# Two graph layers on eight cores: x's first rows issued first and in halves, and the bridge between the layers reordered (residual by an identity product, broadcasts in a row, late sums on two engines)

## The chip, the cores and the metric

One Trainium2 chip; the kernel runs as one program on its 8 cores, a batch element to each, with nothing exchanged between them. The metric is device microseconds of the slowest core, lower is better.

## The reference, cut to what matters

`x` is 8 x 2048 x 256 and `adj` 2048 x 2048, in float32 and int32. Each layer is wrapped in a pre-norm residual:

```python
h = maximum(layernorm(x), 0);  x = x + layer0(h, adj, ...)   # 4 heads of 64, keys in chunks of 256
h = maximum(layernorm(x), 0);  x = x + layer1(h, adj, W, a)  # graph attention, 4 heads of 64

# layer 0: q, k, v projections; for each chunk j of 256 keys a softmax of its own
scores = clip(q @ k_j.T / 8, -10, 10);  scores = where(mask_j == 0, -10, scores)
ctx    = sum over j of softmax(scores) @ v_j
out    = layernorm(ctx @ Wo.T + bo + h) * gamma + beta
# layer 1: Wh = h @ W; e = leaky_relu(ei + ej), masked by adj; softmax over keys; elu(att @ Wh)
```

## The kernel before, in words

Everything is written out by hand in one stream per engine (SyncE for transfers, TensorE, VectorE, ScalarE, GpSimd, called POOL in the rows) with counting semaphores between them. Nothing is scheduled for it: what stands first in an engine's code runs first, and an instruction that waits holds up all behind it.

*Start.* x comes in four blocks of 512 rows (`load_x`, 512 KB each, into `xt`, which lies in the buffer the trace calls `ex`), behind the identity and ahead of the weights `wkT`, `wvT`, `wqT`, `woT`. For each block VectorE takes the moments of its four tiles (`moments_x`), POOL raises the variance to -1/2 (`root_x`), ScalarE and, for tiles 2 and 3 of block 0, VectorE make the normalised `hs` (`make_h`, `H_BY_VECTOR`), TensorE transposes it (`turn_h`) and projects k, v and q. VectorE scales `wqT` before its share of `hs`. A dozen transposes of the identity (`keep_busy`) run on TensorE as soon as the first moments are there.

*Layer 0* then runs over 8 iterations (`it`: 4 blocks of 512 queries, 2 pairs of heads) of 8 key chunks (`c`). A chunk's numerator is `num`, its denominators are one row each; the reciprocal is broadcast to a bank by a matmul with a selection matrix, VectorE multiplies it into `num` (`scale`), and the chunks are summed into `ctx` on POOL (`add`).

*The bridge* is what lies between the last iteration's matmuls and the first product of layer 1. In it the last iteration's reciprocal is taken (L854), its last four chunks (`HC` = 4 to 7) are broadcast (`last_broadcast`) through two banks in turn, scaled and added (on POOL up to chunk 3, on VectorE the rest, `add_late` and L862). `last_y` multiplies the two `ctx` by `woT` into four banks of `ps_s`. Then, for the last block (`n = NI - 1`) and in halves `hv` of two tiles, `add_residual_h` adds the residual `hb` (which stands in `mask_log`'s memory) into `y_last`, `statistics(0, ...)` and POOL's `root` give the moments, `centre` and `norm_and_x` make x1, `statistics(1, ...)` and `root` give the next layer's moments, ScalarE makes h2, TensorE transposes it (`turn_h2`) and projects it (`project_wh`). Block 2 (`n = NI - 2`) is still on its way through the same steps, and `sum_values` adds up projected values in between. In the trace `ps_d` is `bank`, `ps_p` is `side_bank`, h2T is `ex`, and POOL's L1114 and L1120 add the output bias and the shifted beta to the last block's `hb` and `xin`.

## Time and profile before

| | |
|---|---|
| time, median of 3 runs | 614.25 us (613.27 to 615.74) |
| the profiled execution, its own time | 618.28 us |
| its span on the slowest core | 616.1 us (cores 606.3 to 616.1) |
| TensorE matmul busy | 571.0 us, 93% |
| VectorE busy | 507.2 us, 82% |
| ScalarE busy | 322.4 us, 52% |
| POOL busy | 284.8 us, 46% |

The span runs from the first to the last instruction of one core; the execution's own time has some 2 us around it. Busy shares are means over the whole span. The start takes about 47 us, layer 0 to about 392, the bridge to about 427, layer 1 the rest. All instants in the text are us from the span's start.

### The profile page before, as it was taken

The page shows a single profiled execution, that of the slowest core. Times are in us where ns is not written, and L with a number is a line of the kernel's source. Part 1 is how long each engine was busy: PE and PEld are TensorE (multiplying, and loading weights), DVE is VectorE, ACT ScalarE, POOL GpSimd, SP SyncE. Part 2 cuts the span into 40 slices and gives each one's busy share as a digit, 9 for nine tenths or more (in the row PEclk, how much of TensorE's full clock was granted, in tenths as well). Part 3 has the DMA queues.
Part 4 walks back from the last instruction along what each step waited for, and adds up shares of the span by engine and source line. Part 5 has one row for each costly group of instructions (what it writes and reads, how often), then busy time and mean ns, then how long its engine had stood idle before and what let it go on. Part 6 is the DMA issues. An engine that isn't in the chain of part 4 may idle for free. (4 is left out here: it accounts for less than half of the span.)

```text
span 616.1 us, 10335 instructions; the slowest of 8 cores (606.3 to 616.1 us)
## 1 busy us (share of the span) xinstructions
PE 571.0 (93%) x3854; PEld 213.9 (35%) x3854; DVE 507.2 (82%) x659; ACT 322.4 (52%) x563; POOL 284.8 (46%) x188
## 2 busy tenths in 40 slices
PE   3999999899899997999999999787999999999975
PEld 2662223223233233333233333364333333323311
DVE  4549988888998898667995577794999999999994
ACT  2546877567684766764867666326991201201201
POOL 1204456777688887567888669920000200200201
PEclk9999999989999999899999999999999999999998
DMA  7831333223230024210012000311620011020011
...
DMA packets 34682, 35.46 MB, mean 58 GB/s; under 512 B 8888, under 2 KB 25144, under 8 KB 34632
## 3 DMA queue, kind: packets, MB, share of 16 engines
...
## 5 line engine op out<-in xcount | busy, mean ns | idle before, releaser
L1093 POOL TENSOR_TENSOR pair_sum<-ex 128x1024 f32<-128x1024 f32 x63 | 152.3, 2418 | 109.4 <-ACT ex L921 109.4
L690 DVE SCALAR_TENSOR_TENSOR ex<-ps_s,mask_log 128x1024 f32<-128x1024 f32 x128 | 155.0, 1218 | 42.4 <-PE ps_s L439 41.9
L921 ACT ACTIVATE ex<-ex 128x1024 f32<-128x1024 f32 x128 | 135.4, 1058 | 78.1 <-DVE ex L690 77.8
L439 PE MATMUL ps_s<-qT,kT 64*128 64x512 f32 x512 | 143.4, 630 | 12.4 <-DVE ex L690 12.1
L448 PE MATMUL ps_n<-ex,vt 128*32 128x512 f32 x1024 | 125.4, 608 | 0.0
L1307 PE MATMUL ps_n<-pr,hT 128*32 128x512 f32 x1024 | 122.4, 594 | 1.7 <-DVE pr L1386 1.0
L1386 DVE SCALAR_TENSOR_TENSOR pr<-rho,tau,m 128x1024 f32<-128x1024 f32 x96 | 120.8, 1325 | 0.0
L1569 POOL TENSOR_TENSOR fill<-whall,einv 128x512 f32<-128x512 f32 x8 | 14.0, 1764 | 168.7 <-DVE einv L1410 168.7
L439 PEld LDWEIGHTS ps_s<-qT,kT 64*128 64x128 f32 x512 | 51.3, 188 | 78.0 <-DVE ex L690 37.6
L1320 PE MATMUL ps_d<-pr,vrep 128*32 128x512 f32 x480 | 62.3, 593 | 4.5 <-DVE pr L1386 4.5
L1106 POOL TENSOR_TENSOR ctx<-ctx,num 128x512 f32<-128x512 f32 x44 | 59.1, 1343 | 0.3
L1307 PEld LDWEIGHTS ps_n<-pr,hT 128*32 128x32 f32 x1024 | 33.6, 110 | 72.2 <-issue 58.9
L448 PEld LDWEIGHTS ps_n<-ex,vt 128*32 128x32 f32 x1024 | 27.0, 110 | 88.6 <-issue 83.6
L929 ACT COPY num<-ps_n 128x512 f32<-128x512 f32 x64 | 37.3, 583 | 24.0 <-PE ps_n L448 20.4
L466 PE MATMUL ps_r<-rec,sel 64*128 64x512 f32 x57 | 43.8, 768 | 0.9 <-DMA rec<-rec_t 0.9
L712 DVE TENSOR_TENSOR num<-ps_r,num 128x512 f32<-128x512 f32 x59 | 39.4, 667 | 3.0 <-PE ps_r L466 1.7
L1386 DVE SCALAR_TENSOR_TENSOR pr<-pair_sum,tau,m 128x1024 f32<-128x1024 f32 (+1 forms) x34 | 38.7, 1212 | 1.4 <-PEq L276 0.9
L941 ACT ACTIVATE mask_log<-mask_log,minus_lim 128x1024 int8<-128x1024 int8 x32 | 36.3, 1141 | 3.6 <-DVE mask_log L669 3.6
L669 DVE TENSOR_SCALAR mask_log<-adjt 128x1024 int8<-128x1024 int32 x32 | 31.0, 968 | 3.1 <-DMA adjt<-in_adjT 3.1
L460 PE MATMUL bank<-pair_sum,onehot 128*32 128x512 f32 x252 | 33.3, 592 | 0.0
L670 DVE TENSOR_SCALAR m<-adjt 128x1024 int8<-128x1024 int32 x32 | 31.6, 987 | 0.0
L1320 PEld LDWEIGHTS ps_d<-pr,vrep 128*32 128x32 f32 x480 | 15.9, 110 | 41.1 <-issue 26.8
...
## 6 DMA issues: line engine op xcount, KB each, us to landing
...
kT<-s_er SPq DMA_DIRECT2D x1, 2048.0 KB, 10.2
...
```

Of the source, the lines that this page charges most:

```text
L439: mm = pe.matmul(ps_s[:, t, h, :], kT[half(h), it % 2, jt * P:(jt + 1) * P], qT[half(h), it % 2, :], start=True, stop=True)
L448: mm = pe.matmul(ps_n[e:e + QUARTER, :], vt[:, it % 2, c * TPC + t, e:e + QUARTER], ex[:, (it * NC + c) % EXS, t, e // DH, :], start=(t == ...
L466: pe.matmul(dst, sel[:, g % 2 * 2 + g % HC // 2, :], rec[:, g // HC % 2, :], start=True, stop=True).then_inc(spread, 1)
L690: dve.scalar_tensor_tensor(out=ex[:, g % EXS, t, :, :], in0=ps_s[:, t, :, :], scalar=-LIM, in1=mask_log[:, it // KC % 2, c * TPC + t, :].u ...
L712: dve.tensor_tensor(num_slot(it, c), src, num_slot(it, c), ALU.mult).then_inc(scaled, 1)
L921: nc.scalar.activation(e, e, ACT.Exp).then_inc(probs, 1)
L929: nc.scalar.copy(num_slot(it, c), ps_n[:, :]).then_inc(num_saved, 1)
L1093: nc.gpsimd.tensor_tensor(pair_sum[:, g % PSS], ex[:, g % EXS, 0], ex[:, g % EXS, 1], ALU.add).then_inc(summed, 1)
L1106: nc.gpsimd.tensor_tensor(dst, dst, num_slot(it, c), ALU.add).then_inc(added, 1)
L1307: mm = pe.matmul(ps_n[e:e + QUARTER, t % 2, a, :], vq(jt, t % KC * PH + hh)[:, o:o + QUARTER], pr[:, step % PRS, hh, part(a)], start=(jt = ...
L1320: mm = pe.matmul(ps_d[q:q + 32, t % 2, :], factor(jt, t % KC * PH + hh), pr[:, step % PRS, hh, part(a)], start=(jt == 0), stop=(jt == NT - ...
L1386: dve.scalar_tensor_tensor(out=pr[:, step % PRS, hh, i], in0=rho[t][:, hh, i], scalar=tau[:, jt, h:h + 1], in1=m01[:, jt, first + i.start: ...
```

## The change

The first 512 rows of x are issued ahead of the identity and in two halves of 256 rows, each with its own semaphore; moments, roots and the first transposes work on each half, and ten warming transposes stand where twelve did. In the bridge the last block's residual `hb` is put into the output product's banks by a matmul with the identity (`start_y`), so `add_residual_h` is no longer called for it and `statistics` and `centre` read PSUM; the four broadcasts stand in a row behind it, through three banks; POOL adds chunks 4 and 5 behind its shift, VectorE adds 6 and 7 to each other and then to `ctx`; and the second half's first statistics stand ahead of the first half's normalisation. The projection of block 2's tiles and the warming products are moved around these.

```diff
+    def late_bank(c):
+        return (ps_r, ps_p, ps_n, ps_r)[c - HC]
...
+            for k in range(2):
+                sp.dma_start(xt[:, 2 * k:2 * k + 2, :], d["x"][2 * k * P:2 * (k + 1) * P, :].rearrange(
+                    "(t p) f -> p t f", p=P)).then_inc(x0_in[k], 16)
             sp.dma_start(ident[:, :], d["ident"]).then_inc(ident_in, 16)
-            load_x(0)
...
+                if b == 0:
+                    for lo in (0, 2):
+                        if lo:
+                            pe.wait_ge(h_by_vector, 2 * len(H_BY_VECTOR))
+                        else:
+                            pe.wait_ge(h_made, TI - len(H_BY_VECTOR))
+                        for kc in range(KC):
+                            for t in range(lo, lo + 2):
+                                mm = pe.transpose(ps_s[:, 0, kc, t * P:(t + 1) * P], hs[:, 0, t, kc * P:(kc + 1) * P], ident[:, :])
+                            if lo:
+                                mm.then_inc(h_turned, 1)
+                    return
...
+            def start_y(t):
+
+                if t == 0:
+                    pe.wait_ge(hb_made, NI)
+                pe.matmul(bank[t][:, 0:F], ident[:, :], hb_of(NI - 1)[:, t, :], start=True, stop=False)
+
             def last_y(p):
 
                 pe.wait_ge(added, (2 * NI - 1) * (NC - 1))
                 if p:
-                    pe.wait_ge(late, NC // 2)
-                else:
-
-                    pe.wait_ge(wh_saved, 2 * (TI * (NI - 2) + 1))
-                    pe.wait_ge(turn_saved, 2 * (NI - 2) + 1)
+                    pe.wait_ge(late, 2)
                 for t in range(TI):
                     mm = pe.matmul(bank[t][:, 0:F], ctx_of(2 * (NI - 1) + p)[:, t * P:(t + 1) * P], woT[:, p, :],
...
-            keep_busy(pe, held, ps_r, 12)
+            keep_busy(pe, held, ps_r, 10)
...
-                    pe.wait_ge(num_saved, NIT0 * NC)
-                if c >= HC + 2:
-                    pe.wait_ge(scaled, (NIT0 - 1) * NC + c - 1)
-                dst = tail_banks[c % len(tail_banks)]
-                pe.matmul(dst[:, :], sel_rows[:, c - HC, :], den[:, :], start=True, stop=True).then_inc(spread, 1)
+                    pe.wait_ge(turn_saved, 2 * (NI - 2) + 1)
+                if c == HC + 2:
+                    pe.wait_ge(wh_saved, 2 * (TI * (NI - 2) + 1))
+                if c == HC + 3:
+                    pe.wait_ge(scaled, (NIT0 - 1) * NC + HC + 1)
+                pe.matmul(late_bank(c)[:, :], sel_rows[:, c - HC, :], den[:, :], start=True, stop=True).then_inc(spread, 1)
 
             n = NI - 2
-            pe.wait_ge(scaled, (NIT0 - 1) * NC + 1)
-            keep_busy(pe, held, ps_r, 16)
-            last_broadcast(HC)
-            last_broadcast(HC + 1)
             pe.wait_ge(scaled, (NIT0 - 1) * NC + HC)
-            turn_h2(n, 0, bank[0])
-            last_broadcast(HC + 2)
-            project_wh(n, 0, bank[2])
-            last_broadcast(HC + 3)
-            project_wh(n, 1, ps_d)
-
+            keep_busy(pe, held, ps_r, 6)
+            pe.wait_ge(*emptied(side_uses[-1]))
+            turn_h2(n, 0, ps_p)
+            keep_busy(pe, held, ps_r, 6)
+            pe.wait_ge(num_saved, NIT0 * NC)
+            project_wh(n, 0, ps_n)
+            for t in range(TI):
+                start_y(t)
+            for c in range(HC, NC):
+                last_broadcast(c)
             last_y(0)
             last_y(1)
 
+            pe.wait_ge(scaled, NIT0 * NC)
+            project_wh(n, 1, ps_n)
             pe.wait_ge(ones_set, 1)
-            pe.wait_ge(wh_saved, 2 * (TI * n + 2))
             sum_values(pe, held, range(0, TI))
-            pe.wait_ge(*emptied(side_uses[-1]))
             turn_h2(n, 1, ps_p)
             sum_values(pe, held, range(TI, 2 * TI))
-            pe.wait_ge(scaled, NIT0 * NC)
-            for t in (2, 3):
-                project_wh(n, t, tail_banks[t % 2])
+            project_wh(n, 2, ps_r)
+            pe.wait_ge(wh_saved, 2 * (TI * n + 2))
+            project_wh(n, 3, ps_n)
...
-            pe.wait_ge(y_made, 2 * n + 1)
+            pe.wait_ge(centred, 2)
             turn_h2(n, 0, bank[0])
             turn_er(n - 1, ps_p)
-            pe.wait_ge(y_made, 2 * n + 2)
+            pe.wait_ge(centred, 4)
...
+                in_bank = i == 0 and n == NI - 1
+                dve.wait_ge(*((x1_made, done + 1) if i else (y_proj, done + 1) if in_bank else (y_made, done + 1)))
                 if n:
                     dve.wait_ge(l_nb[i], done - 1)
                 for k in range(2):
-                    dve.bn_stats(st[:, o + k, :], y_of(n)[:, hv * 2 + k, :]).then_inc(l_stat[i], 1)
+                    dve.bn_stats(st[:, o + k, :], ps_s[:, hv, k, 0:F] if in_bank else y_of(n)[:, hv * 2 + k, :]).then_inc(l_stat[i], 1)
...
+            def add_late():
+
+                last = NIT0 - 1
+                dve.wait_ge(scaled, NIT0 * NC)
+                pair = num_slot(last, NC - 2)
+                dve.tensor_tensor(pair, pair, num_slot(last, NC - 1), ALU.add).then_inc(late, 1)
+                dve.wait_ge(added, last * (NC - 1) + NC - 3)
+                dve.wait_ge(late, 1)
+                dve.tensor_tensor(ctx_of(last), ctx_of(last), pair, ALU.add).then_inc(late, 1)
...
-                scale(last, c, tail_banks[c % len(tail_banks)][:, :])
-                if c > NC // 2:
-                    add_late(last, c, num_slot(last, c - 1))
-
-            dve.wait_ge(added, last * (NC - 1) + NC // 2 - 1)
-            dve.wait_ge(late, NC // 2 - 1)
-            dve.tensor_tensor(ctx_of(last), ctx_of(last), num_slot(last, NC - 1), ALU.add).then_inc(late, 1)
+                scale(last, c, late_bank(c)[:, :])
+            add_late()
             add_x(n - 1, 1)
             statistics(1, n - 1, 1)
-            add_residual_h(n, 0, ps_s[:, 0, :, 0:F])
             statistics(0, n, 0)
             centre(n, 0)
-            add_residual_h(n, 1, ps_s[:, 1, :, 0:F])
+            statistics(0, n, 1)
             norm_and_x(n, 0)
             statistics(1, n, 0)
-            statistics(0, n, 1)
...
-            save_turn(n, 0, bank[0])
-            save_wh(n, 0, bank[2])
-            save_wh(n, 1, ps_d)
+            save_turn(n, 0, ps_p)
+            save_wh(n, 0, ps_n)
             make_h2(n, 1)
+            save_wh(n, 1, ps_n)
...
+            root_x(0, 2, 0)
+            root_x(2, TI, 1)
+            for b in range(1, NI):
+                root_x(b * TI, (b + 1) * TI, b + 1)
...
+            for c in range(NC // 2, NC - 2):
+                add(NIT0 - 1, c)
```

On TensorE, from the warming products in the bridge on (`ident` the identity, `den_rows` the reciprocals, `adjt` the selection matrices, `waug` the projection of layer 1, `mask_log` the residual `hb`). Before:

```order
L69 MATMUL ps_r<-ident 128x128 [waits a_scaled]
L69 MATMUL ps_r<-ident 128x128 x15
L601 MATMUL ps_r<-den_rows,adjt 128x512 [waits a_inv,a_rows]
L601 MATMUL ps_n<-den_rows,adjt 128x512 [waits a_nsave]
L497 MATMUL ps_s<-ident,hb 128x128 [waits a_h2,a_scaled]
L497 MATMUL ps_s<-ident,hb 128x128 x3
L601 MATMUL ps_r<-den_rows,adjt 128x512 [waits a_scaled]
L504 MATMUL ps_s<-waug,ex 128x264 [waits a_ts]
L504 MATMUL ps_s<-waug,ex 128x264
L601 MATMUL ps_n<-den_rows,adjt 128x512 [waits a_scaled]
L504 MATMUL bank<-waug,ex 128x264 [waits a_ts]
L504 MATMUL bank<-waug,ex 128x264
```

and now, from the transposes behind the first six warming products on:

```order
L513 MATMUL side_bank<-ident,hb 128x128 [waits a_h2,a_ers]
L513 MATMUL side_bank<-ident,hb 128x128 x3
L69 MATMUL ps_r<-ident 128x128 x6
L520 MATMUL ps_n<-waug,ex 128x264 [waits a_ts,a_nsave]
L520 MATMUL ps_n<-waug,ex 128x264
L496 MATMUL ps_s<-mask_log,ident 128x256 [waits a_hb]
L496 MATMUL ps_s<-mask_log,ident 128x256 x3
L618 MATMUL ps_r<-den_rows,adjt 128x512 [waits a_inv,a_rows]
L618 MATMUL side_bank<-den_rows,adjt 128x512 [waits a_ts]
L618 MATMUL ps_n<-den_rows,adjt 128x512 [waits a_whs]
L618 MATMUL ps_r<-den_rows,adjt 128x512 [waits a_scaled]
L504 MATMUL ps_s<-woT,ctx 128x256 [waits a_added]
```

The first broadcast (L601, now L618) stood ahead of block 2's transposes and now stands behind them, behind a projection and behind four identity products; the four broadcasts, which had other work between them, follow each other.

On POOL, from the last block's bias on (`a_hbr` and `a_bo` are its waits). Before:

```order
L1114 TENSOR_TENSOR mask_log<-mask_log,bv 128x1024 [waits a_hbr,a_bo]
L1103 TENSOR_TENSOR ctx<-num 128x512 [waits a_yp,a_scaled]
L1106 TENSOR_TENSOR ctx<-ctx,num 128x512 [waits a_added,a_scaled] x2
L1120 TENSOR_TENSOR mask_log<-mask_log,beta 128x1024 [waits a_hbr,a_bl]
L1148 TENSOR_TENSOR ln<-mv,minus_half 128x2 [waits a_h2,a_lv1]
L1150 TENSOR_TENSOR ln<-mv,ln 128x2 [waits a_lr1]
```

and now:

```order
L1126 TENSOR_TENSOR mask_log<-mask_log,bv 128x1024 [waits a_hbr,a_bo]
L1115 TENSOR_TENSOR ctx<-num 128x512 [waits a_yp,a_scaled]
L1118 TENSOR_TENSOR ctx<-ctx,num 128x512 [waits a_added,a_scaled] x2
L1132 TENSOR_TENSOR mask_log<-mask_log,beta 128x1024 [waits a_hbr,a_bl]
L1118 TENSOR_TENSOR ctx<-ctx,num 128x512 [waits a_added,a_scaled] x2
L1160 TENSOR_TENSOR ln<-mv,minus_half 128x2 [waits a_h2,a_lv1]
L1162 TENSOR_TENSOR ln<-mv,ln 128x2 [waits a_lr1]
```

Two additions into `ctx` (L1118, chunks 4 and 5) have come in behind the shift and ahead of block 2's root.

On VectorE, from the last block's centring of its first half on (`ps_s` the output product's banks). Before:

```order
L755 SCALAR_TENSOR_TENSOR y_last<-y_last,mv,gamma 128x256 [waits a_lv0]
L755 SCALAR_TENSOR_TENSOR y_last<-y_last,mv,gamma 128x256
L726 TENSOR_TENSOR y_last<-ps_s,mask_log 128x512 [waits a_hb,a_yp]
L764 SCALAR_TENSOR_TENSOR y_last<-y_last,ln,mask_log 128x256 [waits a_centred,a_xb,a_lr0]
L764 SCALAR_TENSOR_TENSOR y_last<-y_last,ln,mask_log 128x256
L736 BN_STATS st<-y_last 128x6 [waits a_lb1,a_x1m]
L736 BN_STATS st<-y_last 128x6
L739 BN_AGGR mv<-st 128x2 [waits a_ls1]
L739 BN_AGGR mv<-st 128x2
L742 TENSOR_SCALAR mv<-mv 128x2 [waits a_la1]
L743 TENSOR_SCALAR mv<-mv 128x2
```

and now:

```order
L770 SCALAR_TENSOR_TENSOR y_last<-ps_s,mv,gamma 128x256 [waits a_lv0]
L770 SCALAR_TENSOR_TENSOR y_last<-ps_s,mv,gamma 128x256
L751 BN_STATS st<-ps_s 128x6 [waits a_lb0,a_yp]
L751 BN_STATS st<-ps_s 128x6
L754 BN_AGGR mv<-st 128x2 [waits a_ls0]
L754 BN_AGGR mv<-st 128x2
L757 TENSOR_SCALAR mv<-mv 128x2 [waits a_la0]
L758 TENSOR_SCALAR mv<-mv 128x2
L779 SCALAR_TENSOR_TENSOR y_last<-y_last,ln,mask_log 128x256 [waits a_centred,a_xb,a_lr0]
L779 SCALAR_TENSOR_TENSOR y_last<-y_last,ln,mask_log 128x256
L751 BN_STATS st<-y_last 128x6 [waits a_lb1,a_x1m]
```

The second half's addition of the residual (L726) is gone, and its statistics (L751 and what follows, reading `ps_s`) stand ahead of the first half's normalisation (L764, now L779).

## Rows read from the trace of the kernel before

**Rows 1.** The chain that ended last: engine shares (page), longest piece in time.
```profile
DVE 26%; issue 2%; PE 1%; ACT 1%; DVEq 0%; ACTq 0%
...
428.64 27.43 DVE pr L1386 x24
```

**Rows 2.** Timeline, core 5: start, length (us), engine, line, operation, tiles, count.
```profile
9.80 2.42 PEld L69 LDWEIGHTS ps_r<-ident 128*128 128x128 f32 x12 [9.80 <-issue]
...
10.24 0.43 DVE L791 TENSOR_SCALAR wqT<-wqT 128x512 f32<-128x512 f32 x1 [0.55 <-DMA wqT<-in_wqT]
...
11.22 0.73 DVE L794 TENSOR_SCALAR ex<-ex,hnorm 128x256 f32<-128x256 f32 x2 [0.56 <-POOL hnorm L1139]
...
12.87 1.41 DVE L653 BATCH_NORM_STATS2 st<-ex 128x6 f32<-128x256 f32 x4 [0.38 <-DMA ex<-in_x]
...
14.49 2.53 PE L413 MATMUL ps_n<-hT,y 128*128 128x512 f32 x4
...
18.49 0.88 PEld L403 LDWEIGHTS ps_s<-ident,ex 128*128 128x128 f32 x8 [0.58 <-ACT ex L901]
```

**Rows 3.** Timelines of core 1 (first two rows) and core 7 (third).
```profile
9.10 1.41 DVE L653 BATCH_NORM_STATS2 st<-ex 128x6 f32<-128x256 f32 x4 [6.37 <-DMA ex<-in_x]
...
14.13 1.40 DVE L653 BATCH_NORM_STATS2 st<-ex 128x6 f32<-128x256 f32 x4
...
14.54 3.75 PE L413 MATMUL ps_n<-hT,y 128*128 128x512 f32 x4
```

**Rows 4.** Timeline of the bridge up to the last sum, core 5.
```profile
391.98 1.73 PEld L69 LDWEIGHTS ps_r<-ident 128*128 128x128 f32 x16 [0.84 <-DVE num L712]
...
392.51 1.09 ACT L971 ACTIVATE hb<-y,ln 128x256 f32<-128x256 f32 x2 [1.09 <-POOL ln L1150]
...
392.68 3.35 DVE L854 RECIPROCAL den_rows<-bank 128x512 f32<-128x512 f32 x1
...
396.15 2.68 POOL L1106 TENSOR_TENSOR ctx<-ctx,num 128x512 f32<-128x512 f32 x2
...
396.18 1.10 PE L601 MATMUL ps_r<-den_rows,adjt 128*128 128x512 f32 x2 [2.23 <-DVE den_rows L854]
...
397.31 0.69 DVE L712 TENSOR_TENSOR num<-ps_r,num 128x512 f32<-128x512 f32 x1 [1.28 <-PE ps_r L601]
...
398.60 0.58 ACT L983 COPY ex<-ps_s 128x512 f32<-128x512 f32 x1 [5.00 <-PE ps_s L497]
...
398.79 2.34 POOL L1120 TENSOR_TENSOR mask_log<-mask_log,beta 128x1024 f32<-128x1024 f32 x1
...
398.89 2.79 DVE L773 TENSOR_TENSOR num<-num 128x512 f32<-128x512 f32 x1
...
401.76 1.71 PEld L488 LDWEIGHTS ps_s<-woT,ctx 128*128 128x128 f32 x8
...
404.44 0.69 DVE L862 TENSOR_TENSOR ctx<-ctx,num 128x512 f32<-128x512 f32 x1
...
405.28 1.97 PE L488 MATMUL ps_s<-woT,ctx 128*128 128x256 f32 x8 [1.41 <-DVE ctx L862]
```

**Rows 5.** Timeline at 388 us: an addition on VectorE, one on POOL.
```profile
388.41 1.51 DVE L749 TENSOR_TENSOR y<-y,xin 128x512 f32<-128x512 f32 x1
...
389.33 1.73 POOL L1106 TENSOR_TENSOR ctx<-ctx,num 128x512 f32<-128x512 f32 x1
```

**Rows 6.** Timeline of the bridge behind the last sum, core 5.
```profile
410.49 0.87 DVE L764 SCALAR_TENSOR_TENSOR y_last<-y_last,ln,mask_log 128x256 f32<-128x256 f32 x2
...
412.61 0.74 DVE L736 BATCH_NORM_STATS2 st<-y_last 128x6 f32<-128x256 f32 x2
...
412.78 0.70 POOL L1148 TENSOR_TENSOR ln<-mv,minus_half 128x2 f32<-128x2 f32 x1 [2.71 <-DVE mv L743]
...
414.99 0.88 DVE L764 SCALAR_TENSOR_TENSOR y_last<-y_last,ln,mask_log 128x256 f32<-128x256 f32 x2
...
419.44 0.42 PEld L497 LDWEIGHTS ps_s<-ident,mask_log 128*128 128x128 f32 x4 [0.41 <-ACT mask_log L971]
```

51 lines of the change are left out of this document (19 added, 32 removed).

## The prediction

> **What bounds the kernel now.** I first read the page's shares and its chain of work that ended last, to see which engine has no slack behind the change. VectorE alone makes 26% of the span in that chain, and in order of time it is the layer's products `pr`, in pieces as long as 27.43 us without a pause from 428.64 us on [rows 1], so that a microsecond won or lost before the first of them arrives whole at the end. That answers for everything after the bridge between the layers. Then I read the timeline in order of time in the two stretches that the diff touches: the first 20 us on the slowest core (core 5) and, for contrast, on cores 1 and 7, and the bridge from 390 to 424 us. In each I asked which engine each waiting row names.
>
> At the start, what matters is not the first block of x but the second. TensorE's transposes of block 1 start at 18.49 us, 5.6 us after VectorE began block 1's statistics at 12.87, and that start itself had waited 0.38 us for the transfer of x [rows 2]. From the transposes on TensorE runs matmul behind matmul to the layer's first scores. On core 1 the first block came later (9.10 us) and the statistics of block 1 started at 14.13 with no wait named [rows 3]: there the first block does set the pace. So the cores are of two kinds, and the change acts on one.
>
> In the bridge, the chain is: reciprocal of the sums, 392.68 to 396.03; broadcasts on TensorE; scaling and adding on VectorE; the last sum into `ctx` at 404.44; the last half of the output product at 405.28; statistics and normalisation; the last block's second transposes at 419.44 [rows 4, 6]. Within it the addition that began at 398.89 took 2.79 us, where a scaling of the same shape that reads PSUM took 0.69 [rows 4]. POOL ran its shift by beta over just that stretch (398.79, 2.34 us). The same pair stands at 388.41: an addition of two SBUF tiles took 1.51 us, and POOL's next one 1.73 us [rows 5], against 1.34 (2.68 for two, [rows 4]). VectorE additions with both inputs in SBUF and POOL's operations thus go one after the other: VectorE finished at 401.68, 0.55 us after POOL's end at 401.13, and at 389.92, 0.59 after POOL's next start at 389.33, and that next one was 0.39 us longer for it.
>
> **The change, part by part: the start.** The first 512 KB of x are issued ahead of the identity, in two halves. The weights and blocks 1 to 3 then stand one issue later, about 0.4 us. The first moments come earlier, by something between 0.4 us (one issue) and some 2.5 (a bare estimate: half the bytes of a transfer that let core 1 start at 9.10, with nothing ahead of them). But VectorE next waits for `wqT`, which it got at 10.24 us [rows 2], and which will come no earlier. Only after scaling it (0.43) does it make tiles 2 and 3 of `hs`: 10.7 in place of 11.22. It is 0.5 us free earlier and then waits for block 1, whose landing has the same bytes ahead of it. On cores like 5 I therefore take 0, with ends of -0.3 and +0.5 (the issue). On cores like 1 the gain is up to 14.13 - 12.87 = 1.3 us; I take 1. Which kind the slowest core is, is open; I give core 1's kind three in eight (a choice), so -0.4 us.
>
> TensorE's part: its 12 warming transposes took 2.42 us, 0.20 each, where 16 in the bridge took 1.73, 0.11 each [rows 2, 4]. So it starts at the lower of its two rates, though the granted clock reads full there. After the change ten of them start up to 2.5 us earlier, then four real transposes, then a pause of about 2 us for tiles 2 and 3. On core 7 the four k records behind them lasted 3.75 us against 2.53 on core 5 [rows 2, 3]: the lower rate reached into the projection. This costs 1.2 us per such group, which core 5 can cover: its projection was over before its transposes at 18.49, and now starts about 0.5 earlier. I price it at nothing and keep +1.4 as the end.
>
> **The bridge.** TensorE: the gate moves from the second scaled slot to the fourth, and the six warming products behind it (0.65 us) are over about when h2 is ready, 393.60. Transposes follow (four of the warming products' size with their drain, some 0.65, so 394.3), ScalarE's copy 0.58 to 394.9, six more warming products hidden meanwhile, the projection from 394.97. That one takes 0.88 to issue (four records of 264 columns, 0.22 each at the pace of `last_y`'s eight of 256 in 1.71, [rows 4]), so to 395.85. Then four identity products, as long as `last_y`'s half, 1.71: to 397.56. They stand ahead of the first broadcast, which started at 396.18: **1.4 us later**. Four broadcasts then run in a row at 0.86 each (two records of 512 columns at the same pace). With the 1.13 us from start to scaling (396.18 to 397.31), the four scalings start at about 398.7, 399.5, 400.3 and 401.2. The last ends at 401.9. The additions between them are gone from VectorE; two stand on POOL behind its shift.
>
> POOL: the shift ends at 401.13 (398.79 + 2.34), then adds slots 4 and 5, at 1.34 each. VectorE's pair sum is ready at 401.93. By the rows' rule it waits for the first, ends at 402.45 + 0.55 = 403.0, and POOL's second, lengthened to 1.73, ends at 404.2. The last sum starts at **404.24 against 404.44: -0.2 us**. If POOL does both first, it is 404.4, no gain. The broadcasts' delay costs nothing, since POOL is done 1.2 us after the pair; beyond that cover every late microsecond would count once.
>
> The Trainium skill ("SBUF — State Buffer", section "SBUF: two separate sides") says that a VectorE operation with two SBUF inputs and a GpSimd operation that reads SBUF exclude each other for a whole instruction. By this rule the sums on two engines do not overlap, as priced. If they did, the last sum would start at 401.13 + 2.68 + 0.04 = 403.85, -0.6 us; the trace's 2.79 and 1.51 us speak for the rule.
>
> After the last sum (time T): the output product starts at T + 0.84 as before. The residual is already in the bank, so VectorE saves one addition of 0.7 us (the shape of the last sum's 0.69) ahead of each half's statistics. The second half's statistics (1.3 us, from 412.61 to the centring, which at 0.9 fills the time to 414.99 with little pause) now stand ahead of the first half's normalisation, which so starts at T + 6.05 - 0.7 - 0.7 + 1.3 = T + 6.0, as before (410.49, T + 6.05, [rows 6]). Behind it centre(1) follows its x1 statistics directly. But POOL's order is unchanged: the root of the second half waits behind the root of the first half's x1, which can start at T + 8.3 (2.29 behind the normalisation, as 412.78 behind 410.49); that pair takes about 1.0, the next root 0.70. The second normalisation can start at T + 10.1 to 10.35, where it was at T + 10.55 [rows 6]. Of the 1.3 us moved away, 0.2 to 0.4 is left, and VectorE waits the rest. ScalarE then makes h2 0.2 to 0.4 earlier, but TensorE's own queue before the transposes at 419.44 holds one more projection and a later block of sums: free 0.4 us before them until now, I make it 0.3 later. Left: -0.1 us. With T, **-0.3 us for the bridge**; bounds -1.0 and +0.7.
>
> **The sum.** -0.4 - 0.3 = -0.7 us. The profiled execution took 618.28 us, so 617.6; the median shown is 4.0 us lower, and 614.25 - 0.7 = 613.6.
>
> **The rivals.** What a measurement can tell from no change is about 0.5%, 3.07 us here.
> *Nothing moves (20%).* Every core's second block waits for its transfer and POOL does both additions first: 614.3, or up to 614.9 with the extra issue. For it: core 5's own rows; against it: core 1's.
> *Both gains arrive (12%).* The second block lands earlier too, since large transfers fill the queue from the first issue, and the start wins 2.3; the additions overlap and the tail keeps 0.5: 614.25 - 2.3 - 0.6 - 0.5 = 610.9. Against it: the 0.38 us wait for x, and the 2.79 us row.
> *TensorE falls to its lower rate in the bridge (6%).* Warming products there go from 16 to 12 and are split. From 394.97 the projection takes 1.8, the identity products 3.4 and four broadcasts 6.9 us: scaling ends near 408, the pair at 408.7, T about 409.4, 5 us later, with some 2 us more behind it: 621. It decides by 0.5% once T is 3 us late, that is, when more than 4.2 us (3 and the cover of 1.2) are lost. Against it: TensorE stood idle 2.2 us before 396.18 and its two records still took 1.10 us [rows 4]; here no pause is longer than 1 us.
> *The forecast (62%)*: its own range is 612.3 to 615.3.
>
> **The numbers.** The time is the forecast's, 613.6. The range takes in the case without effect and reaches halfway to both outer ones: 611.2 to 616.0. Faster by over 0.5%: most of the 12% and a little of the forecast, 0.10. Slower: 0.06. The rest, 0.84.
>
> **What would show it.** In the profile after: first statistics of x before 7 us and `wqT`'s scaling still near 10.2; block 1's statistics still waiting for a transfer; identity products ending near 397.5 (counted from the reciprocal: 4.9 us after its start); a pair sum or a POOL addition longer than its fellows; the last sum 11.5 us after the reciprocal's start, 11.76 before; a VectorE pause of about 1 us ahead of the second normalisation; 26.5 us from the reciprocal to the last block's second transposes, 26.76 before. I am wrong if block 1's transposes start 1.5 us earlier on cores like 5, or if the tail keeps more than 0.5 us.

## The result, and the profile after

| | before | after |
|---|---|---|
| time, median (20 runs each) | 613.65 us | 612.09 us |
| ratio after / before | | 0.9970, 95% interval 0.9956 to 0.9984 |
| span of the profiled execution, slowest core | 616.1 us (core 5) | 609.6 us (core 4) |
| spans of its 8 cores | 606.3 to 616.1 | 604.4 to 609.6 |

The change makes the kernel 1.8 us faster (0.3% of 613.65; by the interval 1.0 to 2.7), less than the 0.5% that a comparison of medians alone can tell, though the interval leaves one out. The ratio and all means of runs below leave out the slow executions, in which the cores of one or both dies ran longer at a lower clock (3 of the 20 of after, 1 of the 20 of before), while the medians take them in. The forecast was 613.6 with 611.2 to 616.0, and a chance of 0.84 that nothing measurable would happen; 612.09 lies in that range, and just below the 612.3 to 615.3 of the forecast's own case.

The page of after, on core 4: the span, the busy times of the engines, the chain that ended last.

```profile
span 609.6 us, 10338 instructions; the slowest of 8 cores (604.4 to 609.6 us)
...
PE 567.8 (93%) x3856; PEld 211.5 (35%) x3856; DVE 502.4 (82%) x657; ACT 321.7 (53%) x563; POOL 289.3 (47%) x192
...
DVE 26%; issue 2%; PE 2%; ACT 1%; DVEq 0%; ACTq 0%
```

VectorE lost 4.8 us of work (507.2 before), POOL gained 4.5 (284.8); the chain is still VectorE's 26% [rows 1]. The slowest cores can't be compared directly: the stretch from the first scores to the last reciprocal takes 335.6 us on most cores and 338 to 346 on a few, which are other cores in each kernel; it was 345.6 on core 5 before and 338.4 on core 4 after, and the change doesn't touch it. Over the profiles it is long on 6 of the 16 cores with the old start and on 26 of the 64 with the new one, with means of 337.6 ± 1.4 and 337.0 ± 0.5 (twice the standard error): no difference shown, and one of half a microsecond not excluded. So I cut each core's timeline at its milestones and took the mean over the eight. "Gate 1" is the start of block 1's statistics, "T" the start of the last sum into `ctx`, "maximum" the reduction `gmax` with which layer 1 begins, "`pr`" the first of layer 1's products. All in us; e1 to e12 are the experiments below.

| kernel | first statistics | gate 1 | first scores | reciprocal to T | T to maximum | maximum to `pr` |
|---|---|---|---|---|---|---|
| before | 7.78 | 12.97 | 48.27 | 11.81 | 19.07 | 3.53 |
| after | 3.80 | 12.03 | 47.44 | 11.41 | 18.92 | 2.97 |
| e1 start alone | 3.67 | 12.32 | 47.16 | 11.78 | 19.06 | 3.19 |
| e2 bridge alone | 7.34 | 12.44 | 47.12 | 11.41 | 18.91 | 3.12 |
| e5 shift on VectorE | 3.90 | 12.22 | 47.32 | 10.44 | 18.92 | 2.95 |
| e6 shift last | 3.73 | 12.49 | 47.20 | 10.32 | 22.28 | 2.95 |
| e7 identity late | 3.76 | 12.13 | 47.10 | 11.59 | 18.92 | 2.94 |
| e8 residual on VectorE | 3.75 | 12.40 | 47.21 | 11.58 | 20.52 | 3.09 |
| e9 order of before | 3.89 | 12.88 | 48.36 | 11.40 | 18.92 | 2.94 |
| e10 sums behind | 3.83 | 12.71 | 47.51 | 11.40 | 18.84 | 2.94 |
| e12 together | 4.08 | 10.68 | 46.88 | 10.44 | 18.84 | 2.95 |

*The start.* Timeline of after, core 4 (columns as in [rows 2]).

```profile
3.93 0.75 DVE L669 BATCH_NORM_STATS2 st<-ex 128x6 f32<-128x256 f32 x2 [1.20 <-DMA ex<-in_x]
...
6.76 2.40 PE L69 MATMUL ps_r<-ident 128*128 128x128 f32 x10 [6.76 <-DMA ident<-in_ident]
...
9.85 0.43 DVE L810 TENSOR_SCALAR wqT<-wqT 128x512 f32<-128x512 f32 x1 [3.40 <-DMA wqT<-in_wqT]
...
11.51 0.66 PE L409 MATMUL ps_s<-ident,ex 128*128 128x128 f32 x4 [1.49 <-DVE ex L817]
...
12.18 1.41 DVE L669 BATCH_NORM_STATS2 st<-ex 128x6 f32<-128x256 f32 x4 [0.73 <-DMA ex<-in_x]
...
17.80 1.09 PE L417 MATMUL ps_s<-ident,ex 128*128 128x128 f32 x8 [1.42 <-ACT ex L913]
```

The first statistics come 4 us earlier than before, and 3.4 us of that is spent waiting for `wqT`. Then VectorE waits again, for block 1's transfer; it does so on all eight cores (0.53 to 1.35 us), and the cores that stood like core 1 [rows 3] are gone from this profile: none starts block 1 later than 12.39. (In other runs with this start single cores do, up to 13.96 in e9, and each of them waits for the transfer too.) What is left at the transposes of block 1 is 0.7 us against the 18.49 of core 5 [rows 2]; over all profiles they start at 18.26 ± 0.2 with the new start (64 cores) and at 18.44 ± 0.5 with the old one (16).

*The bridge up to T.* Timeline of after, core 4, from the last reciprocal on; it answers to [rows 4].

```profile
387.00 3.35 DVE L873 RECIPROCAL den_rows<-bank 128x512 f32<-128x512 f32 x1
...
388.73 0.58 ACT L995 COPY ex<-side_bank 128x512 f32<-128x512 f32 x1 [0.81 <-PE side_bank L513]
...
390.42 1.89 PE L496 MATMUL ps_s<-mask_log,ident 128*128 128x256 f32 x8
...
392.15 1.02 PE L618 MATMUL ps_r<-den_rows,adjt 128*128 128x512 f32 x2
...
393.12 2.36 POOL L1132 TENSOR_TENSOR mask_log<-mask_log,beta 128x1024 f32<-128x1024 f32 x1
...
395.43 2.94 POOL L1118 TENSOR_TENSOR ctx<-ctx,num 128x512 f32<-128x512 f32 x2
...
395.78 0.69 DVE L728 TENSOR_TENSOR num<-ps_r,num 128x512 f32<-128x512 f32 x1 [0.17 <-PE ps_r L618]
...
396.51 0.74 DVE L788 TENSOR_TENSOR num<-num 128x512 f32<-128x512 f32 x1
...
398.40 0.69 DVE L791 TENSOR_TENSOR ctx<-ctx,num 128x512 f32<-128x512 f32 x1 [1.15 <-POOL ctx L1118]
...
399.24 1.97 PE L504 MATMUL ps_s<-woT,ctx 128*128 128x256 f32 x8 [1.77 <-DVE ctx L791]
```

The first broadcast starts 5.15 us after the reciprocal, 1.65 later than before, and nobody pays: VectorE's pair sum is over at 397.25 and it waits 1.15 us for POOL, whose two additions took 2.94 instead of 2.68 because the pair sum fell between them.

*Behind T.* The same core, at the end of the bridge; it answers to [rows 6].

```profile
406.71 1.05 PE L520 MATMUL ps_n<-waug,ex 128*128 128x264 f32 x4
...
407.37 0.19 POOL L1162 TENSOR_TENSOR ln<-mv,ln 128x2 f32<-128x2 f32 x1
407.52 0.70 POOL L1160 TENSOR_TENSOR ln<-mv,minus_half 128x2 f32<-128x2 f32 x1
...
408.07 0.17 ACT L1002 COPY eterm<-ps_n 128x8 f32<-128x8 f32 x1
408.13 1.10 ACT L983 ACTIVATE mask_log<-y_last,ln 128x256 f32<-128x256 f32 x2
408.25 0.91 DVE L779 SCALAR_TENSOR_TENSOR y_last<-y_last,ln,mask_log 128x256 f32<-128x256 f32 x2 [0.95 <-POOL ln L1160]
...
412.40 0.84 PEld L75 LDWEIGHTS bank<-hT,ones 128*128 128x128 f32 x4
...
413.27 0.58 PEld L513 LDWEIGHTS ps_s<-ident,mask_log 128*128 128x128 f32 x4
```

VectorE waits 0.95 us for POOL's root, ahead of the second normalisation at T + 9.85. The last transposes (413.27) start right behind the value sums with no wait named, where they waited 0.41 us for ScalarE in [rows 6]: TensorE's own queue holds them now, at T + 14.87 (before T + 15.00).

### The profile page after: what moved, and what is told of

The parts are those of the page before. It is cut to its first block and busy times, and to the rows that moved or that the text cites. A ratio compares the mean times of both kernels' runs of the same rounds, so it can differ in the third digit from the quotient of the medians.

```text
span 609.6 us, 10338 instructions; the slowest of 8 cores (604.4 to 609.6 us)
## 1 busy us (share of the span) xinstructions
PE 567.8 (93%) x3856; PEld 211.5 (35%) x3856; DVE 502.4 (82%) x657; ACT 321.7 (53%) x563; POOL 289.3 (47%) x192
## 5 line engine op out<-in xcount | busy, mean ns | idle before, releaser
L1323 PE MATMUL ps_n<-pr,hT 128*32 128x512 f32 x1024 | 126.6, 594 | 1.6 <-DVE pr L1402 1.0
L462 PE MATMUL ps_n<-ex,vt 128*32 128x512 f32 x1024 | 123.7, 601 | 0.0
L1336 PE MATMUL ps_d<-pr,vrep 128*32 128x512 f32 x480 | 66.1, 593 | 4.3 <-DVE pr L1402 4.3
L1118 POOL TENSOR_TENSOR ctx<-ctx,num 128x512 f32<-128x512 f32 x46 | 61.4, 1334 | 0.4
L941 ACT COPY num<-ps_n 128x512 f32<-128x512 f32 x64 | 37.2, 582 | 21.6 <-PE ps_n L462 16.5
```

The source lines that it names most:

```text
L462: mm = pe.matmul(ps_n[e:e + QUARTER, :], vt[:, it % 2, c * TPC + t, e:e + QUARTER], ex[:, (it * NC + c) % EXS, t, e // DH, :], start=(t == ...
L941: nc.scalar.copy(num_slot(it, c), ps_n[:, :]).then_inc(num_saved, 1)
L1118: nc.gpsimd.tensor_tensor(dst, dst, num_slot(it, c), ALU.add).then_inc(added, 1)
L1323: mm = pe.matmul(ps_n[e:e + QUARTER, t % 2, a, :], vq(jt, t % KC * PH + hh)[:, o:o + QUARTER], pr[:, step % PRS, hh, part(a)], start=(jt = ...
L1336: mm = pe.matmul(ps_d[q:q + 32, t % 2, :], factor(jt, t % KC * PH + hh), pr[:, step % PRS, hh, part(a)], start=(jt == 0), stop=(jt == NT - ...
```

## The experiments

Beside the ratio each kernel has a second measure: the mean span over the eight cores of all its timed runs, less that of the kernel before on the same chip, with twice its standard error. It doesn't depend on which core happened to be the slowest. Pooled over the chips, after stands at -1.8 us (606.89 in 17 runs, 608.67 in 80 of before). The chips differ (608.20, 608.64 and 609.05 for the same kernel before), and which one ran after isn't on record, so a comparison of an experiment with after can be off by some 0.4 us either way.

### e1 and e2: each half of the change alone

e1 keeps the new start and the old bridge, e2 the old start and the new bridge.

```diff
 # e1: the bridge of before, with
+            for k in range(2):
+                sp.dma_start(xt[:, 2 * k:2 * k + 2, :], ...).then_inc(x0_in[k], 16)
 # e2: the bridge of after, with
+            load_x(0)      # behind the identity, in one transfer, twelve warming transposes
```

> Only the start of the change (x ahead in two halves, ten warming products); the bridge as before. Theory (the start is set by the second block's transfer, and its gain is that the first block no longer comes late on some cores): block 1's transposes on all cores between 17.3 and 18.9 us, first scores 0.9 us earlier as a mean over the cores, bridge from the reciprocal's start to the last sum 11.8 us and from there to the maximum 19.07 as before, ratio about 0.9985. Rival (the whole gain is in the bridge): ratio 1.000 and first scores as before. If the time from the maximum to layer 1's first product falls from 3.3 to 2.95 us here too, that part belongs to the length of the program and not to the bridge; if it stays at 3.3, it belongs to the bridge.

Measured: 0.9978 (0.9965 to 0.9992), -0.8 ± 0.6 us. The bridge is that of before (11.78 and 19.06), and block 1's transposes start at 17.33 to 19.08, one core beyond what I had said. The first scores come 1.1 us before those of before, but not before those of e2, which has the old start.

> Only the bridge part of the change; the start as before. Theory: reciprocal to last sum 11.40 us, to the maximum 18.91 more, together 0.6 less than before on every core, and 2.95 in place of 3.3 from there to layer 1's first product if that belongs to the bridge: ratio about 0.9985. Rival (the start makes all of it): ratio 1.000.

Measured: 0.9964 (0.9950 to 0.9977), -1.2 ± 0.5 us. By these errors neither half is shown to be the larger. The milestones of e2 are those of after: -0.40 to T, -0.16 from T to the maximum, and -0.41 from the maximum to `pr`, a stretch of which neither kernel changes a line. The first scores of e1 (47.16) and e2 (47.12) are alike, though only one has the new start, so single profiles can't tell the start's gain. Pooled over all profiles with one start or the other it is 47.70 ± 0.6 (16 cores) against 47.41 ± 0.3 (64 cores): about -0.3, not separated from nothing.

The stretch from the maximum to `pr` comes apart in two. Timeline of before, core 2, whose maximum started at 412.69:

```profile
414.14 0.39 POOL L1190 PARTITION_ALL_REDUCE gall<-gmax  x1 [6.72 <-issue]
...
416.96 1.34 ACT L1481 ACTIVATE pair_sum<-kT,gall 128x512 f32<-128x512 f32 x2 [0.59 <-PEq L276]
```

All engines meet at the end of a block of the program, and ScalarE's is the last visible instruction ahead of it. From its end to its restart before has 0.59 us on all eight cores, and every other kernel 0.28 or 0.29 (104 cores), e1 with the old bridge and e2 with the old start among them. So 0.30 us of the gain belong to neither half, and stand in the -0.8 of e1 as well as in the -1.2 of e2; what in the program of before costs them is open. The rest is POOL's reduction over the partitions, which starts 0.40 us after the maximum or later, up to 1.46, here with no wait named: later than 0.45 on 13 of the 16 cores with the old bridge, and on 6 of the 96 with the new one. Its mean start is 0.69 us after the maximum in before, 0.65 in e1, 0.58 in e2 and 0.43 in after. That goes with the bridge, and no run shows why.

### e11: the first rows of x in one piece

```diff
-            for k in range(2):
-                sp.dma_start(xt[:, 2 * k:2 * k + 2, :], ...).then_inc(x0_in[k], 16)
+            load_x(0)
```

> The changed kernel, with the first rows of x still ahead of the weights but as one transfer of 512 KB in place of two of 256 KB. Theory: what block 1 waits for is its own transfer and not block 0's statistics, so block 1's statistics start at 12.0 to 12.3 us and the first scores at 47.2 to 47.7 us on the mean of the cores, as in the changed kernel (12.03 and 47.44), while the first statistics start later, at 4.5 to 5.5 us instead of 3.80. Rival: the two parts carry the gain of the start; then the first scores are back by 0.4 us or more, at 47.9 to 48.3 us.

Measured: 0.9974 (0.9958 to 0.9989), -1.5 ± 0.4 us; first statistics 4.92, gate 1 at 12.55, first scores 47.41. The first statistics lose 1.1 us and the scores nothing. Gate 1 came later than I had said (12.55, not 12.0 to 12.3), as it did in e9 and e10 on the same chip (12.88, 12.71), which have the two halves. The halving isn't worth anything that these runs show; the place of x in the queue is what counts.

### e3 and e4: block 0 freed from `wqT`, block 1 ahead of the weights

e3 puts the scaling of `wqT` behind tiles 2 and 3 of `hs`; e4 also issues block 1 right behind `wkT`.

```diff
 # e3
-            dve.wait_ge(wq_in, 16)
-            dve.tensor_scalar(wqT[:, :, :], wqT[:, :, :], DH ** -0.5, None, ALU.mult).then_inc(wq_scaled, 1)
...
+            dve.wait_ge(wq_in, 16)
+            dve.tensor_scalar(wqT[:, :, :], wqT[:, :, :], DH ** -0.5, None, ALU.mult).then_inc(wq_scaled, 1)
             moments_x(1 * TI, 2 * TI, x_in[1])
 # e4, also
+                if w == "wkT":
+                    load_x(1)
```

> The change, with VectorE making tiles 2 and 3 of hs before it scales wqT, not after. Theory (the second block's transfer sets the pace, the wait for wqT of 2.2 to 3.6 us is hidden): block 0's second transposes about 2 us earlier, near 8.5 to 9, block 1's transposes unchanged within 0.3 us on the mean, time unchanged. Rival (the first block's end sets the pace, and the wait for wqT ate the gain): block 1's transposes and the first scores 1 us or more earlier, ratio to the kernel before 0.995 or less.

Measured: 0.9939 (0.9917 to 0.9960) in 3 runs, -2.0 ± 0.9 us. Timeline of core 5: block 0's second transposes are there by 7.94 (with the first), and block 1's are not earlier for it.

```profile
7.94 1.86 PE L409 MATMUL ps_s<-ident,ex 128*128 128x128 f32 x8
...
12.42 1.41 DVE L669 BATCH_NORM_STATS2 st<-ex 128x6 f32<-128x256 f32 x4 [1.71 <-DMA ex<-in_x]
...
18.05 1.97 PE L417 MATMUL ps_s<-ident,ex 128*128 128x128 f32 x8 [4.03 <-ACT ex L913]
```

The ratio is the one I had given the rival (0.995 or less), but the rows are the theory's: block 1's transposes are at 17.68 on the mean (17.83 in after), the first scores at 47.67, no earlier than 47.44, and everything behind them is as in after. A ratio from three runs doesn't outweigh them.

> As the kernel with hs first, and block 1 of x issued behind wkT alone, ahead of wvT, wqT and woT. Theory: 768 KB less stand ahead of block 1, at some 300 GB/s 2.5 us; block 1's statistics start near 9.5 to 10.5 in place of 12.2, its transposes near 15.5 to 16.5, the first scores 1 to 2 us earlier wherever the small tables of the bias do not come last: ratio about 0.994 to 0.996. Rival (the transfers share the engines, so that order does not matter): statistics of block 1 within 0.5 us of 12.2.

Measured: 0.9945 (0.9928 to 0.9962), -1.8 ± 0.5 us; gate 1 at 12.00, first scores 47.73. Timeline of core 5:

```profile
12.93 0.43 DVE L819 TENSOR_SCALAR wqT<-wqT 128x512 f32<-128x512 f32 x1 [3.71 <-DMA wqT<-in_wqT]
13.27 1.40 DVE L671 BATCH_NORM_STATS2 st<-ex 128x6 f32<-128x256 f32 x4
```

The wait for x is gone and a wait of 3.71 us for `wqT`, which now has 512 KB more ahead of it, stands in its place one instruction earlier. So block 1's transfer had been the pace-maker, as forecast, and what stood next to it in VectorE's queue took the role over. What I had said of the size was wrong all the same: gate 1 at 9.5 to 10.5 and the first scores 1 to 2 us earlier didn't come, and 12.00 is even the number of the rival, that the order of the transfers doesn't matter. The rows speak against that rival: no core waits for x here, where all eight did in after, and in e12, where `wqT` no longer stands ahead of block 1's statistics, they start at 10.68. Both kernels have after's mean span within the error (606.6 and 606.9 against 606.9).

### e5 and e6: who holds T

e5 moves the shift by beta from POOL to VectorE's pause behind the reciprocal; e6 leaves it on POOL, behind the two additions.

```diff
 # e5, VectorE
             dve.reciprocal(den[:, :], ps_d[:, :]).then_inc(inverted, 1)
+            dve.wait_ge(beta_less_one, 1)
+            dve.wait_ge(hb_relu, TI * NI)
+            dve.tensor_tensor(xin_of(n), xin_of(n), beta[:, :].unsqueeze(1).broadcast_to([P, TI, F]), ALU.add).then_inc(xb_made, 1)
 # e5, POOL
-            shift(NI - 1)
             for c in range(NC // 2, NC - 2):
                 add(NIT0 - 1, c)
 # e6, POOL
-            shift(NI - 1)
             for c in range(NC // 2, NC - 2):
                 add(NIT0 - 1, c)
+            shift(NI - 1)
```

> The change, with the shift of the last block's x by beta made by VectorE in its pause behind the reciprocal (2.9 us, it waits there for the first broadcast) and not by POOL ahead of its last two additions. Theory (POOL's queue ends the sums, and its reads and VectorE's go one after the other): VectorE gets in between POOL's first and second addition, POOL's third ends 1.2 us later than now, its fifth near 10.4 to 10.7 us after the reciprocal's start in place of 11.37; last sum at 10.5 to 10.8 in place of 11.40, everything behind as before, about -0.7 us. Rival (the broadcasts, 1.65 us later than before the change, end the sums): last sum at 11.4 as now.

Measured: 0.9950 (0.9931 to 0.9970), -2.4 ± 0.6 us. Timeline of core 4, whose reciprocal started at 385.76:

```profile
389.02 1.16 DVE L876 TENSOR_TENSOR mask_log<-mask_log,beta 128x1024 f32<-128x1024 f32 x1
389.24 6.30 POOL L1121 TENSOR_TENSOR ctx<-ctx,num 128x512 f32<-128x512 f32 x4
...
395.27 0.82 DVE L788 TENSOR_TENSOR num<-num 128x512 f32<-128x512 f32 x1
396.19 0.69 DVE L791 TENSOR_TENSOR ctx<-ctx,num 128x512 f32<-128x512 f32 x1
```

T comes at 10.43 after the reciprocal (10.44 on the mean, 10.5 to 10.8 said), 0.97 earlier, and no wait is named ahead of it: the scalings, hence TensorE's broadcasts, hold it now. The same 1024 elements a partition took POOL 2.36 us and VectorE 1.16 us in a time in which it had nothing to do.

> The change, with POOL's shift behind its additions of chunks 4 and 5 and not ahead of them. Theory (an addition of two SBUF tiles on VectorE and a POOL operation exclude each other for their whole length): the pair sum ends near 10.2 us after the reciprocal's start, POOL then takes the ports for 2.36 us, the last sum shows some 2.8 us for its 0.69 and the output product's last half starts near 13.2, 1 us later than now (12.2). Rival (they only share): last sum at 10.3 with about its own 0.7 us, the product near 11.1, 1.1 us earlier than now.

Measured: 1.0001 (0.9986 to 1.0015), +0.9 ± 0.5 us: the whole gain of the change is gone, and 1 us more. Timeline of core 2, then the granted clock (PEclk) over the product that waits for T, on core 2 and on core 6.

```profile
391.77 0.70 DVE L788 TENSOR_TENSOR num<-num 128x512 f32<-128x512 f32 x1
391.89 2.78 POOL L1132 TENSOR_TENSOR mask_log<-mask_log,beta 128x1024 f32<-128x1024 f32 x1
392.58 2.64 DVE L791 TENSOR_TENSOR ctx<-ctx,num 128x512 f32<-128x512 f32 x1
...
395.37 3.51 PE L504 MATMUL ps_s<-woT,ctx 128*128 128x256 f32 x8 [2.63 <-DVE ctx L791]
```

```profile
core 2: us, PE busy (x) PEld busy (x) DVE busy (x) ACT busy (x) POOL busy (x), PEclk, DMA share, GB/s
395.30:398.90 3.60, 3.54 (x9) 2.91 (x10) 3.10 (x14) 0.65 (x2) 0.95 (x3) 0.56 0.46 149
```

```profile
core 6: us, PE busy (x) PEld busy (x) DVE busy (x) ACT busy (x) POOL busy (x), PEclk, DMA share, GB/s
402.50:404.50 2.00, 1.99 (x9) 1.79 (x10) 1.90 (x8) 0.00 (x0) 0.11 (x1) 1.00 0.33 104
```

T comes earlier (10.32) but the last sum takes 2.64 us, because both its inputs lie in SBUF and POOL's shift had begun: it ends 0.55 us behind POOL, the number of [rows 4]. The product so starts at T + 2.79 in place of T + 0.84, 1.95 us later. On core 6 that is all (20.87 from T to the maximum against 18.92). On the other seven TensorE, idle for 2.63 us, came back at a granted clock of 0.53 to 0.67 over the product (0.56 in the window shown), most of it at the lower of its two levels, 1.2 GHz, and the product took 2.84 to 3.64 us instead of 1.97. This is the forecast's third rival, that TensorE falls to its lower rate, and I had not counted on it in this experiment.

### e7: identity products behind the broadcasts

```diff
-            for t in range(TI):
-                start_y(t)
             for c in range(HC, NC):
                 last_broadcast(c)
+            for t in range(TI):
+                start_y(t)
```

> The change, with the four identity products behind the four broadcasts and not ahead. Theory (their 1.7 us ahead of the first broadcast are covered by POOL): first broadcast 3.5 us after the reciprocal's start as before the change, pair sum 1.6 us earlier or held by POOL's shift, last sum within 0.2 us of 11.40, time unchanged. Rival (the broadcasts' delay counts): last sum at 9.8 to 10.5, 1 us less in all.

Measured: 0.9971 (0.9956 to 0.9986), -1.1 ± 0.4 us. Broadcasts 1.6 us earlier, T 0.18 *later* (11.59). Timeline of core 3:

```profile
397.33 1.10 DVE L788 TENSOR_TENSOR num<-num 128x512 f32<-128x512 f32 x1
397.83 3.12 POOL L1118 TENSOR_TENSOR ctx<-ctx,num 128x512 f32<-128x512 f32 x2
...
400.99 0.69 DVE L791 TENSOR_TENSOR ctx<-ctx,num 128x512 f32<-128x512 f32 x1 [2.56 <-POOL ctx L1118]
```

The earlier pair sum begins while POOL still works on its shift (395.52 to 397.88), waits for it and then holds up both additions. The delay of the broadcasts in the change was not only covered, it was slightly useful.

### e8: the residual by VectorE again, all else as after

```diff
-            for t in range(TI):
-                start_y(t)
...
+            add_residual_h(n, 0, ps_s[:, 0, :, 0:F])
             statistics(0, n, 0)
             centre(n, 0)
+            add_residual_h(n, 1, ps_s[:, 1, :, 0:F])
             statistics(0, n, 1)
```

> The change without its identity products: the last block's residual is added by VectorE into y_last again, in the change's new order otherwise. Theory: last sum at 11.4 us; behind it both VectorE additions of 0.7 us stand ahead of the first half's normalisation, which starts 1.3 to 1.4 us later, so that the maximum comes near 20.0 to 20.3 us after the last sum and not 18.92. Rival (TensorE's queue sets the tail, VectorE's additions hide in it): maximum within 0.2 us of 18.92.

Measured: 1.0002 (0.9985 to 1.0019), +0.6 ± 0.5 us. T is at 11.58 as in e7, since here too the broadcasts start earlier and the pair sum meets POOL's shift. From T to the maximum 20.04 or 20.05 us on three cores, and 20.60 to 21.60 on those where the product behind T took 2.93 us or more. Where the product took 1.97 us, the two VectorE additions cost 1.13 us (20.05 - 18.92); the rest goes with the clock again (0.50 to 0.64 granted over the product on those five cores, 1.00 on the three), since without the identity products TensorE idles 3.53 us ahead of it.

### e9, e10: what holds the tail

e9 puts the second half's statistics back behind the first half's normalisation. e10 also exchanges two blocks of TensorE's queue.

```diff
 # e9
-            statistics(0, n, 1)
             norm_and_x(n, 0)
             statistics(1, n, 0)
+            statistics(0, n, 1)
 # e10, also
-            sum_values(pe, held, range(NT - TI - 2, NT - TI))
             turn_h2(n, 1, bank[1])
+            sum_values(pe, held, range(NT - TI - 2, NT - TI))
```

> The changed kernel, except that between the layers the second half's statistics of the last block of the new layer stand where they stood before the change: behind the first half's normalisation and residual transfer, no longer ahead of them. The identity products, the broadcasts in a row and the sums on two engines stay. Theory: in the changed kernel VectorE had to wait 0.9 us for POOL's root before its normalisation because that root stands behind the others on POOL; with the second half's statistics later, POOL has the first half's root sooner, and VectorE reaches the normalisation 0.5 to 0.8 us earlier, but it has one more stretch of work between the two halves. From the start of the last sum to the first maximum: 18.2 to 18.6 us where the changed kernel has 18.92. Rival: this stretch is set by TensorE's queue and not by VectorE, and stays at 18.8 to 19.2. Start and the long middle part unchanged. Ratio to before 0.996 to 0.997 either way.

Measured: 0.9983 (0.9967 to 0.9999), -1.4 ± 0.4 us. My theory falls: VectorE's second normalisation is at T + 9.39, 0.46 earlier, and T to the maximum stays at 18.92. Timeline of core 4, T = 395.46:

```profile
403.44 0.20 POOL L1162 TENSOR_TENSOR ln<-mv,ln 128x2 f32<-128x2 f32 x1
...
403.77 1.05 PE L520 MATMUL ps_n<-waug,ex 128*128 128x264 f32 x4
...
404.85 0.88 DVE L779 SCALAR_TENSOR_TENSOR y_last<-y_last,ln,mask_log 128x256 f32<-128x256 f32 x2
...
405.13 0.17 ACT L1002 COPY eterm<-ps_n 128x8 f32<-128x8 f32 x1
405.19 1.10 ACT L983 ACTIVATE mask_log<-y_last,ln 128x256 f32<-128x256 f32 x2
```

The first half's root is ready 1 us earlier than in after (T + 8.18 against T + 9.16), and ScalarE makes the first half's h2 at T + 9.73 in both: it stands behind the copy of block 2's last projection, which TensorE reaches only at T + 8.31 because it works through its queue without a gap from the output product (T + 0.84) on.

> The same order of VectorE, and on TensorE's queue the two value sums that stood ahead of the second pair of transposes of the last block now stand behind them. Theory of a bound by TensorE's queue: from the start of the last sum to the first maximum falls to 18.0 to 18.4 us, by more than the change of VectorE's order alone gives. Rival (VectorE and ScalarE set it, TensorE only waits there): the same as with VectorE's order alone, within 0.1 us.

Measured: 0.9981 (0.9965 to 0.9997), -1.8 ± 0.4 us; T to the maximum 18.84. The transposes come at T + 14.22 in place of T + 14.87, but the projection behind them still has the sums ahead of it and starts at T + 16.38 (after: 16.39). The size I gave (18.0 to 18.4) was wrong, and 18.84 is within the 0.1 us of the rival; what the rows show is that I had moved the work within TensorE's queue, not out of the way.

### e12: together

e3's idea (`wqT`'s scaling, here behind block 1's statistics), e4's transfer, e5's shift, e9 and e10.

```diff
             moments_x(1 * TI, 2 * TI, x_in[1])
+            dve.wait_ge(wq_in, 16)
+            dve.tensor_scalar(wqT[:, :, :], wqT[:, :, :], DH ** -0.5, None, ALU.mult).then_inc(wq_scaled, 1)
```

> All that helped or was free, together: the changed kernel with the second block of x loaded right behind the first weight and its statistics ahead of the scaling of wqT, the shift of the residual for the last sum on VectorE in place of POOL, the second half's statistics in the order of before, and the two value sums behind the second pair of transposes. Expected: block 1's statistics at 9.9 to 11.0 us; reciprocal to last sum 10.44 us (11.41 in the changed kernel); last sum to first maximum 18.0 to 18.6 us; reciprocal to first maximum 1.2 to 1.8 us less than in the changed kernel. If the start is bound by block 1's transfer and by what stands behind it on VectorE, first scores come 0.5 to 1.2 us sooner than 47.44; rival for the start: TensorE's transposes and projections set it, and the first scores stay at 47.2 to 47.6. Ratio to before 0.992 to 0.994.

Measured: 610.83 us against 614.18, 0.9941 (0.9917 to 0.9966), -3.6 ± 0.6 us: by mean span the fastest of all, before and after included (after -1.8); by ratio e3's three runs stand level with it. Gate 1 is at 10.68 and block 1's transposes at 16.5 (17.8 in after), T at 10.44, the tail 18.84. From the reciprocal to the maximum that is 1.05 us less than in after, where I had said 1.2 to 1.8: the tail (18.0 to 18.6 said) didn't follow. The first scores gained only 0.6 us of the 1.3. What holds them, on six of e12's eight cores too, shows in this timeline of after, core 4:

```profile
22.39 0.17 DVE L820 TENSOR_SCALAR bq<-bq 128x2 f32<-128x2 f32 x1 [8.12 <-DMA num<-in_sel]
22.47 1.40 DVE L669 BATCH_NORM_STATS2 st<-ex 128x6 f32<-128x256 f32 x4
...
29.53 1.04 PE L417 MATMUL ps_s<-ident,ex 128*128 128x128 f32 x8
```

VectorE waits 8.12 us for the last of five small transfers, and block 2's statistics are queued behind it. Block 2's transposes start either 9.5 us after block 1's or 7.14 us after this row, whichever is later (39 and 25 of the 64 cores with after's start; one and six of e12's eight, and one that is held by something else). From them to the first scores it is 19.07 us on nearly every core.

## Why the prediction came out as it did

*Size.* -0.7 us was said and about -1.8 measured: right in sign, right that it is below 0.5%, and within its range, but the sum was less than half the effect. The term that was too small is "bridge -0.3 us": e2 measured -1.2 ± 0.5. By the profiles its two steps, T and the tail, gave -0.4 and -0.15, and 0.56 us more came from a stretch that the forecast had moved along unchanged, 0.30 of them from neither half of the change.

*The start, -0.4: the size fits, but isn't shown.* Its mechanism was there: the wait for `wqT` hides the first block's gain, block 1's transfer sets the pace on every core, and the cores of core 1's kind (three of eight before: gate 1 at 13.88 to 14.13) are the ones that gain. Pooled profiles give -0.3, with an error of 0.7; e1's runs give -0.8 ± 0.6, and -0.5 of that is left without the 0.30 us at the end of the block. Two bounds were off. The first statistics came 4.0 us earlier where I had allowed 2.5, which is without effect. And `wqT`, "which will come no earlier", was there at 9.59 on the mean, 10.36 before, although e2 with the old issue order had 9.90, so most of that is not the change. I missed the second gate, the small transfers ahead of block 2's statistics, although it stood in the trace of before too (7 of 16 cores with the old start); it swallows part of what block 1 wins.

*The lower rate of the warming transposes, priced at nothing: held on most cores.* Ten took 2.40 us on core 4, and on core 5 the k projection took 2.90 and 2.67 us per four records against 1.95 and 1.88 on core 4; but block 1's transposes still waited 0.47 us for ScalarE there. On core 2 they did not: its four k records took 3.75 us, and block 1's transposes started 6.57 us after gate 1, where 5.62 or 5.63 is the time on five of the eight cores. With the new start they come over 0.3 us late in this way on 17 of 64 cores, with the old one on 1 of 16; it takes back 0.1 us on the mean.

*T.* Broadcast 1.65 us later (said 1.4), scalings from 6.21 us after the reciprocal (6.0), pair sum ended at 10.25 (10.3), POOL's second addition lengthened to 1.60 (1.73; 2.94 less 1.34), T at 11.40 (11.56), pause of VectorE 1.15 (cover 1.2). Against the profiled 11.76 the gain was -0.36 where -0.2 was said; the missing 0.16 us is nearly all POOL's second addition, which I had lengthened by too much. That VectorE's sum of two SBUF tiles and POOL's work exclude each other was the rule on which it stood, and e6 shows it in its plainest form, 2.64 us for 0.69. The Trainium skill ("SBUF — State Buffer", section "SBUF: two separate sides") states the same exclusion; the traces agree, with VectorE's addition ending 0.55 us behind POOL's operation wherever one met the other between the reciprocal and T.

*The tail, -0.1: the size held, and the reason partly.* Second transposes at T + 14.87 (T + 15.00 before, -0.13), VectorE's pause 0.95 us (said 1), second normalisation at T + 9.85 (10.1 to 10.35; the two POOL operations I put at 1.0 us took 0.92 and began 0.1 earlier). TensorE's queue taking the gain was in the text. But it takes it earlier than I put it, by way of block 2's projection and ScalarE's copy, so the statistics moved ahead neither helped nor hurt (e9), and the pause of VectorE I listed as a loss is none.

*What was not in the sum:* the stretch from the maximum to the first product, 3.25 to 4.29 us on the eight cores before, 2.94 to 3.16 after. I took everything behind the second transposes as shifted whole. Of its 0.56 us, 0.30 are the shorter restart at the end of the block, on every core of every kernel but before, and 0.26 the earlier start of POOL's reduction; no run settles the cause of either. For e2 the profiles give -0.40, -0.16 and -0.41, together -1.0, within the error of its -1.2. For the change they give -0.40, -0.15, -0.56 and the pooled start's -0.3, together -1.4, against -1.8 ± 0.4 by the spans.

*The rivals.* Nothing moves: the start is close to it, the bridge not. Both gains arrive (610.9): the additions didn't overlap. TensorE at its lower rate: not in this change (after: 1.97 us behind a pause of 1.77, on all eight cores), but the mechanism is real and near: a pause of 2.63 us in the same place brought it on seven cores of eight. The forecast's "no pause is longer than 1 us" was wrong: this one is 1.77 us. And its evidence against the rival, two records at full pace behind 2.2 us idle [rows 4], came from one of the two cores of before that show it. On the other six the same two records, behind 2.22 to 2.36 us idle, took 1.58 to 2.04 us at a granted clock of 0.50 to 0.71. Timeline of before, core 0:

```profile
387.78 2.04 PE L601 MATMUL ps_r<-den_rows,adjt 128*128 128x512 f32 x2 [2.36 <-DVE den_rows L854]
```

It cost next to nothing there (reciprocal to T 11.80 to 11.83 us on the six, 11.76 and 11.77 on the two), since VectorE's first addition had to wait for POOL's shift either way and ended 9.0 us after the reciprocal's start on all eight. At 2.63 and 3.53 us too it went either way from core to core.
